# Router logits of a MoE layer on one core: four products into one column range, or one in each column group and a product that adds them

**Profiler page.** The page is one execution under the profiler, slowest core; times in us unless marked ns, Lnnn a source line. Parts: engine busy times, 40 slices in busy tenths (PEclk is TensorE's granted clock), DMA queues, the critical chain, the costliest instruction groups (busy, mean ns, idle before and its releaser), DMA issues.

```text
span 1336.2 us, 31481 instructions
## 1 busy us (share of the span) xinstructions
PE 1293.7 (97%) x12297; PEld 1055.7 (79%) x12297; DVE 937.2 (70%) x1877; ACT 663.1 (50%) x1843; POOL 413.0 (31%) x477
## 2 busy tenths in 40 slices
PE   7999899999999999999999999999999998999998
PEld 7987667777777778888888888888888876778886
DVE  6549677887786666777677777677766785565663
ACT  4447333433333655545555555555555652565552
POOL 3213445445432021222231131312212222536453
PEclk9999999999999999999999999999999997999999
DMA  8962142222322201102011030110202103755530
GB/s 260 325 220 64 58 151 94 76 89 97 105 90 103 72 9 41 56 17 104 9 72 49 17 104 17 71 50 17 72 17 104 48 28 109 227 188 176 168 110 22
DMA packets 69232, 123.74 MB, mean 93 GB/s; under 512 B 12313, under 2 KB 20529, under 8 KB 69090
## 3 DMA queue, kind: packets, MB, share of 16 engines
q1 hardware_dynamic: 60770, 98.17, 22.4%
q0 software_dynamic: 8320, 23.62, 5.1%
HBM read 83.19 MB, written 42.07 MB: 94 GB/s over the span
## 4 chain that ended last, share of the span: by engine, by line
PE 80%; DVE 10%; ACT 4%; DMA 3%; issue 2%; SPq 0%; POOL 0%; DVEq 0%; POOLq 0%; ACTq 0%
PE bank L70 18%; PE bank L72 16%; PE bank L71 16%; PE bank L2251 6%; PE bank L2239 5%; PE bank L2272 4%; PE bank L2377 2%; PE bank L2264 2%; PE bank L1232 2%; PE bank L1262 1%; DMA raw<-in_L_xattn_Wkv_dram 1%; DMA raw<-in_L_attn_Wqkv_dram 1%; ACT b_prob L1576 1%; PE bank L1206 1%; PE bank L2312 1%
## 5 line engine op out<-in xcount | busy, mean ns | idle before, releaser
L1576 ACT ACTIVATE b_prob<-bank,b_neg_top 128x155 f32<-128x155 f32 x496 | 186.8, 405 | 118.7 <-DVE b_neg_top L1776 110.9
L70 PE MATMUL bank<-turned_h,big_h 128*128 128x512 f32 x320 | 130.6, 408 | 1.1 <-DVE turned_l L2030 0.8
L72 PE MATMUL bank<-turned_h,big_l 128*128 128x512 f32 x320 | 125.4, 392 | 0.0
L71 PE MATMUL bank<-turned_l,big_h 128*128 128x512 f32 x320 | 124.9, 390 | 0.0
L70 PE MATMUL bank<-b_wo_h,b_ot_h 128*128 128x512 f32 x256 | 113.6, 444 | 0.2 <-DVE b_ot_l L1805 0.2
L1776 DVE TENSOR_REDUCE b_neg_top<-bank 128x6 f32<-128x930 f32 (+1 forms) x93 | 94.3, 1013 | 26.9 <-PE bank L2251 26.8
L2239 PEld LDWEIGHTS bank<-ident,b_prob 128*128 128x128 f32 x640 | 93.3, 191 | 24.6 <-DVE b_pt L1793 8.6
L2239 PE MATMUL bank<-ident,b_prob 128*128 128x128 f32 x640 | 103.1, 283 | 5.6 <-DVE b_pt L1793 4.8
L1576 ACT ACTIVATION_READ_ACCUMULATOR b_prob<-bank,b_neg_top 128x1 f32 x496 | 102.6, 207 | 0.0
L72 PE MATMUL bank<-b_wo_h,b_ot_l 128*128 128x512 f32 x256 | 102.2, 399 | 0.0
L71 PE MATMUL bank<-b_wo_l,b_ot_h 128*128 128x512 f32 x256 | 101.3, 396 | 0.0
(11 more groups left out here) (345 smaller groups left out, 3367.5 us busy)
## 6 DMA issues: line engine op xcount, KB each, us to landing
wide<-in_L_ffn_W_dram SPq DMA_DIRECT2D x16, 1024.0 KB, 5.5
slot_rows<-empty_row SPq DMA_DIRECT2D x8, 1032.0 KB, 14.0
a_xr<-in_x_dram SPq DMA_DIRECT2D x32, 256.0 KB, 2.7
x_scratch<-a_xr SPq DMA_DIRECT2D x32, 256.0 KB, 2.3
tiles<-x_scratch SPq DMA_DIRECT2D x32, 256.0 KB, 3.8
rows<-x_scratch SPq DMA_DIRECT2D x32, 256.0 KB, 3.3
out_dram<-rows SPq DMA_DIRECT2D x32, 256.0 KB, 2.0
rows<-slot_rows SPq DMA_DIRECT2D x7, 1032.0 KB, 7.9
```

Of the source, the lines that this page charges most:

```text
L70: pe.matmul(out, lh, rh, start=first, stop=False)
L71: pe.matmul(out, lh, rl, start=False, stop=False)
L72: return pe.matmul(out, ll, rh, start=False, stop=last)
L1576: last = act.activation(prob[:, n % 2, j, h:h + 2 * L2 - 1:2], s_banks[:, h, o:o + L2], ACT.Exp, bias=neg_top[:, n % 2, h, j:j + 1], accum ...
```

**Starting point.**

| | before |
|---|---|
| median of 3 | 1336.73 us (1335.52 to 1339.26) |
| profiled execution | 1337.94 us, span 1336.2 us |
| PE busy | 1293.7 us, 97% of the span |
| PEld, DVE, ACT, POOL busy | 1055.7, 937.2, 663.1, 413.0 us |
| PE busy from 500 to 980 us | 3 times 158.75 of 160 us, granted clock 1.00 |
| chain that ended last | PE 80%, DVE 10%, ACT 4%, DMA 3%, issue 2% |
| logits, L2377 | 256 passes on PE (34.4 us), 256 weight loads of 192 ns |
| idle of PE ahead of L2239, the turned probabilities | 5.6 us in all, 4.8 of it until DVE's copy b_pt |

**Task.**

```python
x = x + attn(layernorm(x), ...)
x = x + xattn(layernorm(x), ctx, ...)
y = layernorm(x)                      # (4096, 512)
logits = y @ Wr + br                  # (4096, 8)
probs = softmax(logits)
gate, idx = max(probs), argmax(probs)
pos = cumsum(one_hot(idx)) * one_hot(idx)   # place within the expert, kept if < 512
# experts: relu(x @ W1[e] + b1[e]) @ W2[e] + b2[e], times gate
```

**Modification.** For tiles 0 to 25 the logits come in two parts. `quarters` makes the router's weights the stationary operand: they are padded from 8 to 32 columns, and chunk k of the turned tile, 128 columns, is streamed past them into partitions 32k to 32k + 31 of `xy_bank`, columns 128 to 255. ACT copies those 128 columns over chunk 0 of `yt` (`keep_parts`). `logits` then is one product: the copied parts as weights, and `merge` (128 x 8, ones where a row belongs to the column's expert) streamed past them. Tiles 26 to 31 keep the four products. In the steps with t = 3, the turn of the tile and its copy on ACT come ahead of the eighth query product instead of behind it. Small buffers are merged or shared to make room.

```diff
+Q = 32
-        wr_sb = sb("wr_sb", [P, KD, E])
+        wr_sb = sb("wr_sb", [P, KD, Q])
...
+    def quartered(n):
+        return 0 <= n < NT - G - 2
...
+        def keep_parts(n):                                    # ACT
+            need(act, s["parted"], n + 1)
+            act.activation(yt[:, 0, :], xy_bank[:, P:2 * P], ACT.Copy).then_inc(s["parts_kept"], 1)
...
                 w_copy(n - 1)
+            if tiled(n - 2):
+                turned_y(n - 2)
             if t == 3 and querying:
                 q_copy(i + 1, 7)
-            if tiled(n - 2):
-                turned_y(n - 2)
             if n == NT - 1:
                 expert_split(7)
             if t < 3 and querying and (i or t > 1):
                 q_copy(i + 1, (0, 2, 4)[t])
+            if quartered(n - 2):
+                keep_parts(n - 2)
             if tiled(n + 1):
                 expo(n + 1, 2)
...
+            dve.memset(wr_sb[:, :, E:Q], 0.0).then_inc(s["wr_padded"], 1)
+            dve.tensor_reduce(merge[:, :], ident.rearrange("p (q r) -> p r q", r=Q)[:, 0:E, :], AX.X, ALU.add)\
+                .then_inc(s["wr_padded"], 1)
...
+        def quarters(n):                                      # PE
+            need(pe, s["y_evac"], n + 1)
+            pe.wait_ge(s["wr_padded"], 2)
+            for k in range(KD):
+                last = pe.matmul(xy_bank[k * Q:k * Q + Q, P:2 * P], wr_sb[:, k, :], yt[:, k, :], start=True, stop=True)
+            last.then_inc(s["parted"], 1)
+
         def logits(n):
+            if quartered(n):
+                need(pe, s["parts_kept"], n + 1)
+                pe.matmul(xy_bank[:, 0:E], yt[:, 0, :], merge[:, :], start=True, stop=True).then_inc(s["l_done"], 1)
+                return
             need(pe, s["y_evac"], n + 1)
             for k in range(KD):
-                last = pe.matmul(xy_bank[:, 0:E], yt[:, k, :], wr_sb[:, k, :], start=k == 0, stop=k == KD - 1)
+                last = pe.matmul(xy_bank[:, 0:E], yt[:, k, :], wr_sb[:, k, 0:E], start=k == 0, stop=k == KD - 1)
             last.then_inc(s["l_done"], 1)
...
             if now:
                 turn_p(n, 4)
+            if shown:
+                turn_y(n - 2)
             if asked and t == 3:
                 queries(i + 1, 7)
-            if shown:
-                turn_y(n - 2)
             if asked and t < 3 and (i or t > 1):
                 queries(i + 1, (0, 2, 4)[t])
+            if quartered(n - 2):
+                quarters(n - 2)
             if past and asked and t == 3:
                 output(n - 1, 6, 7)
             if ahead:
                 scores(n + 1, 2)
```

More of the change, by code:

```diff
@@ L314, in _ @@
         with nc.allow_non_contiguous_dma(reason="32 bytes of a row"):
-            sp.dma_start(wr_sb[:, :, :], wr.rearrange("(k p) e -> p k e", p=P)).then_inc(biases_loaded, 16)
+            sp.dma_start(wr_sb[:, :, 0:E], wr.rearrange("(k p) e -> p k e", p=P)).then_inc(biases_loaded, 16)
         for u in range(5, NC + 2):
@@ L1399, in cross_attention @@
     stats = {k: sb(f"b_{k}_stats", [P, 6]) for k in kinds}
-    mv = {k: sb(f"b_{k}_mv", [P, 2]) for k in kinds}
-    var_eps = {k: sb(f"b_{k}_var", [P, 1]) for k in kinds}
+    mv = {k: sb(f"b_{k}_mv", [P, 2]) for k in kinds[:2]}
+    var_eps = sb("b_var", [P, 3])
+    var_eps = {k: var_eps[:, j:j + 1] for j, k in enumerate(kinds)}
     rstd = {k: sb(f"b_{k}_rstd", [P, G if k == "y" else 1]) for k in kinds}
     neg_wr = sb("b_neg_wr", [P, E])
+    merge = sb("b_merge", [P, E])
     logit = sb("b_logit", [P, G, E])
-    p_e, q_e, r_e = (sb(f"b_{k}_e", [P, G, E]) for k in "pqr")
-    onehot = sb("b_onehot", [P, G, E])
+    q_e, onehot = sb("b_q_e", [P, G, E]), sb("b_onehot", [P, G, E])
+    p_e, r_e = q_e, onehot
     before = sb("b_before", [P, G + 1, E])
-    c4 = {k: sb(f"b_{k}", [P, G]) for k in ("top4", "sum4", "gate4", "rank4", "pos4", "slot4")}
+    routing = sb("b_routing", [P, 6, G])
+    c4 = {k: routing[:, j, :] for j, k in enumerate(("top4", "sum4", "gate4", "rank4", "pos4", "slot4"))}
     counts = sb("b_counts", [P, 2, G, E])
     slot_idx = sb("b_slot_idx", [P, G], I32)
-    names = ("padded wr_summed wr_negated x_loaded0 x_loaded1 x_loaded2 x_loaded3 x_normed x_turned "
+    names = ("padded wr_summed wr_negated wr_padded parted parts_kept x_loaded0 x_loaded1 x_loaded2 x_loaded3 x_normed x_turned "
              "x_high x_low q_done q_evac s_done s_max s_exp s_recip s_scaled pt_turned pt_evac pt_evac_act o_done "
@@ L2331, in count @@
                 need(pe, s["y_evac"], first + G + 1)
+                need(pe, s["parts_kept"], min(first + G + 1, NT - G - 2))
             else:
@@ L2504, in opening @@
             for k in range(KD):
-                last = pe.matmul(w_bank[:, 0:E], ones[:, :], wr_sb[:, k, :], start=k == 0, stop=k == KD - 1)
+                last = pe.matmul(w_bank[:, 0:E], ones[:, :], wr_sb[:, k, 0:E], start=k == 0, stop=k == KD - 1)
             last.then_inc(s["wr_summed"], 1)
```

**Estimate beforehand.** PE was taken to bound the kernel, busy 158.75 of every 160 us. Saving 8.1 us over 26 tiles, less 2 us of waits, gave about 6 us: 1330.3 us, range 1326.5 to 1334.

**Effect.** Run time stayed within half a per cent, down by 0.35%.

The changed kernel takes 1332.86 us (median of 12 runs, 1329.0 to 1339.76) against 1337.05 us (12 runs) before: ratio 0.9965, 95% interval 0.9952 to 0.9978, so 0.35% faster, with an interval of 0.22% to 0.48%.

A forecast was written before the change was run, and what follows sets the result against it.

The forecast's parts named there:

- the two main prices: Per tile in the new logits: quarters 0.36 us, priced by a self-attention block of their shape; adding product 0.24 us.
- the terms taken back: Off the 8.1 us gain: 1 us waiting for ACT's copy, about 1 us more waiting for DVE.
- The main cause of the gain: Logits: eight passes, 0.91 us, replaced by overlapping quarters and adding product; 0.31 us a tile, 8.1 us for 26 tiles.
- Waiting for ACT's copy: At the quarters, PE waits for ACT's copy of the turned tile: 0.1 to 0.2 us in six t = 0 tiles, 1 us.
- The swapped order at t = 3: At t = 3 the swap removes one change between fp32r and f32 blocks, the quarters add one: neutral.
- More waiting for DVE: PE's 4.8 us wait for DVE's copies of probabilities grows as its path shortens, taking back about 1 us.
- The slower side that it feared: Quarters don't overlap, 0.114 us a pass: 1.15 us a tile against 0.91, 6 us more, 1343 us; slower had chance 0.04.

**Why the prediction was right, and where its steps missed.**

The forecast was 1330.3 us, in a range of 1326.5 to 1334, 6.4 us faster; measured are 1332.86 us, 4.2 us faster by the medians. In a second batch the same two kernels were 7.0 us apart (1332.61 against 1339.6 us), so the time of the whole kernel says little about single terms. They are judged by the stage of the change, from the first block of value products (tile 0) to the last (tile 31), which became 4.6 us shorter. The direction, the mechanism and the two main prices were right; the terms taken back from it were missing or mis-sized. Steps are named by t, the tile's index modulo 4.

**The main cause of the gain, right.** The old logits paid for eight passes with 128 x 128 weights, 0.91 us a tile, to stream 8 columns each. The new ones put four narrow products (the quarters: the router's weights, padded to 32 columns, are stationary, and the turned tile streams past them) into four column groups that work at the same time. Forecast were 0.36 us for them, taken from a block of the same shape elsewhere in the kernel, and 0.24 us for the adding product; measured 0.356 and 0.244 us. That the groups' overlap is the cause was shown by putting all four products into one group: the block took 0.99 us instead of 0.36 us, passes about 109 ns apart instead of four within 20 ns, and the kernel 1349.55 us against 1332.61 us, slower than the 1339.6 us of the kernel before on that chip. (This variant also adds all passes into one place; value products that do so in two column groups still start in pairs 6 to 7 ns apart.) The Trainium skill, "TensorEngine Tiling (Array Packing)", When to Use Tiling, names this very swap of the stationary and the streamed operand, with fourfold column tiling, for a right side 32 columns wide. The trace agrees (0.91 us became 0.36 us), but the profit of 0.55 us a tile is cut to 0.31 us by the product that must add the parts.

**Waiting for ACT's copy, missed in the first tile.** The forecast charged 0.1 to 0.2 us in each of six steps with t = 0, 1 us in all, for PE's wait until ACT has copied the turned tile. These steps saved 0.24 us instead of 0.31 us each, so it came to 0.4 us. But tile 0 was not looked at: there DVE's maxima are late, ACT's exponentials stand ahead of the copy, and PE waits 1.58 us, 0.98 us of it new.

**The swapped order at t = 3, wrong.** The step was that moving the tile's turn (its four transposing passes) beside the turned probabilities removes one change between fp32r and f32 blocks and the quarters add one, so nothing is lost. Changes are not all alike. A turn between fp32r blocks is nearly free (0.39 us, and the query products ahead of it 2.82 us); a turn ahead of another turn took 0.47 us and query products ahead of the quarters 2.92 us. So 0.55 us went into a block of 0.36 us, and with 0.10 us saved instead of 0.31 us in each of seven steps 1.5 us were lost. Of the 0.21 us lost a step 0.08 us is the turn that another turn follows, and about 0.09 us goes with the shape of the weights: over the whole stage a block of the same 128*128 shape started 0.23 us after the last fp32r product, and the quarters, 128*32, 0.32 us after it. With the turn moved alone, in the kernel before and without quarters, the stage took 642.7 us instead of 641.6 us, there by a different route: the next scores had to wait for ACT's copy of the eighth query product.

**More waiting for DVE, not there.** The forecast took back 1 us because PE would wait longer for DVE's copies of the probabilities. The wait is 4.8 us in 8 times, before and after. That this 1 us was taken back all the same is luck: it stood in for losses that the forecast did not see.

**A lower granted clock, not foreseen.** Near the end of the stage PE idles 1.6 us before and after the change; in both profiles of the changed kernel the clock was at half rate for 3.4 us about then, which cost 0.53 to 0.58 us, and so it was with all quarters in one column group (0.54 us). In the profiles of the kernel before, of the turn moved alone and of the quarters behind the scores PE idled as long and kept the clock. Three against three, each kernel but one profiled once: it may follow from the change, and no run shows how.

**The sum.** 26 x 0.31 = 8.1 us, less 1.0 (tile 0), 0.4 (t = 0), 1.5 (t = 3) and 0.6 (clock), is 4.6 us, the stage's measured gain. The forecast took back 2 us in place of 3.5 us, and of these four it had named only the second. The slower side that it feared, passes that do not overlap, is what the single column group built: 1349.55 us, 10 us slower than the kernel before and 11.7 us in the stage. That is more than the 6 us it was priced at, as a pass that streams 128 columns took 0.124 us and not 0.114 us (8.4 us in 26 tiles), and the losses named above came on top.

**What to carry to other kernels.**

Where a narrow result makes a large operand the weights, make the narrow one the weights, spread the contraction over column groups, and count the product that adds the parts; price it by a block of the same shape in the trace. Then put the new block where the shape of the weights changes anyway: here, between fp32r products and scores it cost no join more, between two 64*128 blocks 0.2 us a tile, two thirds of the gain. Look at the first repetition of a loop by itself: PE's wait for ACT's copy, about 0.1 us at most in later steps, was 1.58 us there.

**What the runs showed of the hardware.**

- Four f32 products in four column groups, two passes each, start in two fours: four passes 6 to 7 ns apart and, 113 ns after, four more. As passes of one group stand 109 ns apart, each four must hold one pass of every group, so a product's two passes do not follow each other directly. In one group the passes stand 109 to 110 ns apart, but for the first gap of 133 ns.
- A change in the shape of the weights cost 0.07 to 0.10 us: between 64*128 products a block of 128*32 ones took 0.10 us to enter and 0.10 us to leave; from a fp32r product (128*128) the next block started after 0.23 us if it was a fp32r product or a turn, after 0.32 us if it was quarters (128*32) or scores (64*128).
- From one turn by the identity into the next it was 0.12 us, from a turn into a fp32r product 0.03 to 0.04 us.
- After nearly equal idling of PE (1.6 us in two pieces, of 0.55 and 1.03 us) the granted clock fell to 1.2 GHz for 3.4 us in three profiles and stayed at 2.4 GHz in three others.
